# A two-layer graph network: PE-counted first sort, pipelined mix, single-tile aggregation, batched edge attention

### What does this kernel compute?

```python
# layer 0, graph: sum over edges, grouped by source node
support = x @ hamilton(weight)
agg = segment_sum(edge_weight[:, None] * support[col], row, n)
y = tanh(batchnorm(agg))
# layer 0, mix: linear attention, then a two-layer MLP
Q, K = elu(q) + 1, elu(k) + 1
msg = layernorm(((Q @ KV) / (Q @ K.sum(axis=1) + 1e-6)) @ Wm)
x = x + layernorm(relu(concat([x, msg]) @ W1) @ W2)
# layer 1, graph: attention over the edges that enter a node
z = x @ W_func.T
e = leaky_relu(concat([z[src], z[dst], w]) @ W_att.T)      # w: 64 features of the edge
alpha = segment_softmax(e, dst)
h = segment_sum(alpha * z[src], dst)
```

### Which lines change?

The first sort gets its counts from TensorE: VectorE writes all one-hots as BF16 in four instructions, TensorE sums them over the partitions with a triangular matrix, and the ranks of the first 64 columns are computed and released to the scatter ahead of the other 327; the second sort counts in the same way. The mix works on run n and run n+1 at once. In e0 a group is one tile (416 tiles in place of 448): one VectorE instruction compares eight tiles, ScalarE scales each by its weight, the gather reads its indices where the table lies, and the edge features are reduced by TensorE. In e1 a group is two tiles (440 in place of 512), eight tiles are a batch, the scores of a batch are shifted, masked and turned in one chain, the denominator is a column of ones of the gathered row, and one VectorE scan keeps the running maximum of a batch. The two loops of the edge stages and that of the mix are written out instead of hardware loops.

```diff
...
-GT0, GT1 = 2, 4
-EU = 16
-EU1 = 32
+GT0, GT1 = 1, 2
+TB0, RING0 = 8, 16
+TB = 8
+RING1 = 4
...
+            t_q(t, 0)
+            t_nd(t, 0)
+            t_m(t, 0)
+            t_q(t, 1)
+            for n in range(NR):
+                t_turned(t, n)
+                if n + 1 < NR:
+                    t_nd(t, n + 1)
+                t_hidden(t, n)
+                if n + 1 < NR:
+                    t_m(t, n + 1)
+                if n + 2 < NR:
+                    t_q(t, n + 2)
+                t_y(t, n)
+        def a_q(a, n):
...
+        def v_onehots(v, n):
+            first, end = PARTS[n]
+            w = end - first
+            v.tensor_tensor(oh[:, first:end, :], blkF[:, first:end].unsqueeze(2).broadcast_to([LANES, w, NT]),
+                            iota[:, 0:NT].unsqueeze(1).broadcast_to([LANES, w, NT]), ALU.is_equal
+                            ).then_inc(S("s_oh"), 1)
+        def t_lanes(t, sort):
+            for k, (first, end) in enumerate(CHUNKS):
+                t.wait_ge(S("s_oh"), sort * len(PARTS) + (end - 1) // PART + 1)
+                j = t.matmul(psum[0][:, 0:(end - first) * NT], upto[:, :],
+                             oh[:, first:end, :].rearrange("p c b -> p (c b)"),
+                             start=(k == 0), stop=(k == len(CHUNKS) - 1))
+            j.then_inc(S("s_lanes"), 1)
+            t.wait_ge(S("s_incl"), sort + 1)
+            t.matmul(psum[0][:, 0:NT], last[:, :], incl[:, :], start=True, stop=True).then_inc(S("s_sums"), 1)
...
+        def v_ranks(v, blocks_, first, end, carry=False):
+            at = slice(first, end)
+            for n, b in enumerate(blocks_):
+                v.tensor_tensor_scan(run[:, n, at], one_row[:, at], oh[:, at, b], offs[:, b:b + 1],
+                                     ALU.mult, ALU.subtract)
+            v.drain()
+            for n, b in enumerate(blocks_):
+                v.copy_predicated(pos[:, at], ohm[:, at, b], run[:, n, at])
+                if carry:
+                    v.tensor_copy(offs[:, b:b + 1], run[:, n, end - 1:end])
+                v.drain()
...
+        def p_edges0(p):
+            for t in range(T0):
+                u = t % RING0
+                if t >= RING0:
+                    p.wait_ge(S("e0_sum"), t - RING0 + 1)
+                    p.sem_inc(S("holds_waits"), 1)
+                p.indirect_dma_start(g0[:, u, :], None, tab0,
+                                     bass.IndirectOffsetOnAxis(ap=slots_[:, t, 1:2].bitcast(I32), axis=0)
+                                     ).then_inc(S(f"e0_in{u // 4}"), 16)
+        def v_cmp(v, b):
+            if b >= 2:
+                v.wait_ge(S("e0_sel"), TB0 * (b - 1))
+            v.tensor_tensor(cmp[:, b % 2, :].rearrange("p (k r) -> p k r", k=TB0),
+                            iota[:, 1:R + 1].unsqueeze(1).broadcast_to([128, TB0, R]),
+                            slots_[:, b * TB0:(b + 1) * TB0, 0].unsqueeze(2).broadcast_to([128, TB0, R]), ALU.is_equal
+                            ).then_inc(S("e0_cmp"), 1)
+        def a_sel(a, b):
+            a.wait_ge(S("e0_cmp"), b + 1)
+            for k in range(TB0):
+                t = b * TB0 + k
+                if t >= RING0:
+                    a.wait_ge(S("e0_sum"), t - RING0 + 1)
+                a.activation(sel[:, t % RING0, :], cmp[:, b % 2, k * R:(k + 1) * R], ACT.Identity,
+                             scale=slots_[:, t, 2:3]).then_inc(S("e0_sel"), 1)
+        def t_e0(t, b):
+            for k in range(TB0):
+                n = b * TB0 + k
+                if n >= 4:
+                    t.wait_ge(S("e0_acc"), n - 3)
+                t.wait_ge(S("e0_sel"), n + 1)
+                if n % 4 == 0:
+                    t.wait_ge(S(f"e0_in{n % RING0 // 4}"), 64 * (n // RING0 + 1))
+                t.matmul(psum[2 + n % 4][0:R, 0:D], sel[:, n % RING0, :], g0[:, n % RING0, :], start=True, stop=True
+                         ).then_inc(S("e0_sum"), 1)
...
+        def v_acc0(v, b):
+            blocks = load_blocks(gblk0, b * TB0, TB0)
+            for k in range(TB0):
+                n = b * TB0 + k
+                v.drain()
+                v.wait_ge(S("e0_sum"), n + 1)
+                a = turn(AGG[:, ds(blocks[k], 1), :])
+                v.tensor_tensor(a, a, psum[2 + n % 4][0:R, 0:D], ALU.add).then_inc(S("e0_acc"), 1)
...
+        def p_edges1(p):
+            for t in range(T1):
+                b = t // TB
+                if t % TB == 0 and b >= RING1:
+                    p.wait_ge(S("e1_sum"), GB * (b - RING1 + 1))
+                    p.sem_inc(S("holds_waits"), 1)
+                p.indirect_dma_start(g1[:, t % (RING1 * TB), :], None, tab1,
+                                     bass.IndirectOffsetOnAxis(ap=slots_[:, t, 1:2].bitcast(I32), axis=0)
+                                     ).then_inc(S(f"e1_in{b % RING1}"), 16)
+        def v1_far(v, b):
+            if b >= 2:
+                v.wait_ge(S("e1_x"), TB * (b - 1))
+            v.tensor_tensor(far[:, b % 2, :].rearrange("p (k r) -> p k r", k=TB),
+                            iota[:, 1:R + 1].unsqueeze(1).broadcast_to([128, TB, R]),
+                            slots_[:, b * TB:(b + 1) * TB, 0].unsqueeze(2).broadcast_to([128, TB, R]), ALU.not_equal)
+        def v1_scores(v, b):
+            first = b % RING1 * TB
+            v.wait_ge(S(f"e1_in{b % RING1}"), 16 * TB * (b // RING1 + 1))
+            v.tensor_tensor(gs[:, b % 2, :], g1[:, first:first + TB, D], slots_[:, b * TB:(b + 1) * TB, 2], ALU.add
+                            ).then_inc(S("e1_gs"), 1)
+        def v1_max(v, b):
+            for pair in range(2):
+                v.wait_ge(S("e1_dt"), 2 * b + pair + 1)
+                v.tensor_reduce(gmx[:, b % 2, 2 * pair:2 * pair + 2],
+                                scores(b, pair).rearrange("p (w e) -> p w e", w=2), AX_X, ALU.max)
+            v.drain()
+            g, q = slice(b * GB, (b + 1) * GB), b % 2
+            after = slice(b * GB + 1, (b + 1) * GB + 1)
+            v.tensor_tensor(gmx[:, q, :], gmx[:, q, :], dG[:, g], ALU.add)
+            v.drain()
+            v.scalar_tensor_tensor(lk[:, q, :], gmx[:, q, :], 0.01, gmx[:, q, :], ALU.mult, ALU.max)
+            v.drain()
+            v.tensor_tensor_scan(mrun[:, after], blk_new[:, g], lk[:, q, :], mrun[:, b * GB:b * GB + 1],
+                                 ALU.add, ALU.max)
+            v.drain()
+            v.tensor_tensor(fall[:, q, :], mrun[:, g], blk_new[:, g], ALU.add)
+            v.tensor_tensor(bsA[:, q, :], dG[:, g], mrun[:, after], ALU.subtract)
+            v.scalar_tensor_tensor(bsB[:, q, :], dG[:, g], 0.01, mrun[:, after], ALU.mult, ALU.subtract)
+            v.drain()
+            v.tensor_tensor(fall[:, q, :], fall[:, q, :], mrun[:, after], ALU.subtract).then_inc(S("e1_max"), 1)
+        def v1_prob(v, b):
+            for pair in range(2):
+                j = 2 * b + pair
+                v.wait_ge(S("e1_exp"), j + 1)
+                v.tensor_tensor(E1[:, j % 2, :], E1[:, j % 2, :], E2[:, j % 2, :], ALU.max).then_inc(S("e1_p"), 1)
+        def v1_acc(v, b, pair, blocks):
+            for w in range(2 * pair, 2 * pair + 2):
+                g = b * GB + w
+                v.drain()
+                v.wait_ge(S("e1_sum"), g + 1)
+                a = turn(AGGW[:, ds(blocks[w], 1), :])
+                v.scalar_tensor_tensor(a, a, rsc[:, b % 2, w:w + 1], psum[6 + g % 2][0:R, 0:ROW1], ALU.mult, ALU.add
+                                       ).then_inc(S("e1_acc"), 1)
...
+        def a1_scores(a, b):
+            q = b % 2
+            a.wait_ge(S("e1_gs"), b + 1)
+            if b >= 2:
+                a.wait_ge(S("e1_dt"), 2 * (b - 1))
+            for k in range(TB):
+                a.activation(xe[:, q, k, :], far[:, q, k * R:(k + 1) * R], ACT.Identity,
+                             bias=gs[:, q, k:k + 1], scale=-BIG).then_inc(S("e1_x"), 1)
+        def a1_exp(a, b):
+            q = b % 2
+            a.wait_ge(S("e1_max"), b + 1)
+            a.activation(rsc[:, q, :], fall[:, q, :], ACT.Exp)
+            for pair in range(2):
+                j = 2 * b + pair
+                if j >= 2:
+                    a.wait_ge(S("e1_pt"), j - 1)
+                for w in range(2):
+                    at = slice(w * GS, (w + 1) * GS)
+                    u = 2 * pair + w
+                    a.activation(E1[:, j % 2, at], scores(b, pair)[:, at], ACT.Exp, bias=bsA[:, q, u:u + 1])
+                    k = a.activation(E2[:, j % 2, at], scores(b, pair)[:, at], ACT.Exp, bias=bsB[:, q, u:u + 1],
+                                     scale=0.01)
+                k.then_inc(S("e1_exp"), 1)
+        def a1_turned(a, b):
+            for pair in range(2):
+                j = 2 * b + pair
+                a.wait_ge(S("e1_pt"), j + 1)
+                if j >= 2:
+                    a.wait_ge(S("e1_sum"), 2 * (j - 1))
+                a.copy(Ps[:, j % 2, :, :], psum[4 + j % 2][:, :].rearrange("p (k r) -> p k r", k=2 * GT1)[:, :, 0:R]
```

(201 more changed lines are left out.)

690 lines of the change are left out of this document (294 added, 396 removed).

### Where does the old version spend its time?

One profiled execution on the slowest core, in us unless ns is written; L12 is line 12 of the kernel. 1 busy time (PEld: TensorE's weight loads), 2 busy tenths in 40 slices (PEclk: granted clock), 3 DMA queues, 4 the chain that ended last, 5 costly groups with the idle time before them and its releaser, 6 DMA issues.

```text
span 3331.4 us, 40723 instructions
## 1 busy us (share of the span) xinstructions
PE 2118.3 (64%) x8676; PEld 1613.4 (48%) x8676; DVE 1631.8 (49%) x4659; ACT 846.4 (25%) x2219; POOL 2020.5 (61%) x2046
## 2 busy tenths in 40 slices
PE   0586766455544554379918867777776663699970
PEld 0354544333333333257715556666665533588860
DVE  6643344355567634310054447777775774300107
ACT  0231221000000002012204445656554401122220
POOL 0577777677777778756656767777776410244430
PEclk9988788666666655589958879999998885699995
DMA  5010000344444551033210034333449700266662
GB/s 147 16 25 2 1 1 2 102 128 129 128 127 127 113 48 29 17 118 111 83 45 18 19 80 104 103 103 102 103 98 77 57 7 32 89 195 199 190 153 109
DMA packets 144994, 277.88 MB, mean 83 GB/s; under 512 B 58182, under 2 KB 75309, under 8 KB 143791
## 3 DMA queue, kind: packets, MB, share of 16 engines
q0 software_dynamic: 81856, 157.04, 22.1%
q1 hardware_dynamic: 61784, 113.88, 10.8%
q10 hardware_dynamic: 1300, 6.40, 0.5%
HBM read 240.59 MB, written 36.58 MB: 83 GB/s over the span
## 4 chain that ended last, share of the span: by engine, by line
PE 30%; POOL 19%; DVE 15%; issue 13%; DVEq 10%; DMA 9%; ACT 2%; POOLq 2%; ACTq 0%; SPq 0%; PEldq 0%
POOL slot L705 16%; PE bank L1151 8%; PE bank L1161 8%; DMA SCR<-tab,gi 7%; PE bank L794 6%; POOL SCR L769 3%; DVEq L1516 2%; DVE WD L1581 2%; POOLq L224 2%; DVE SCR L1510 2%; DVE SCR L1552 1%; PE bank L1362 1%; DVEq L662 1%; PE bank L1367 1%; DMA SCR<-yt 1%
## 5 line engine op out<-in xcount | busy, mean ns | idle before, releaser
L769 POOL DMA_INDIRECT SCR<-tab,gi x960 | 934.1, 973 | 343.0 <-issue 257.3
L705 POOL DMA_INDIRECT slot<-rec,place x782 | 807.6, 1033 | 348.5 <-issue 237.7
L794 PE MATMUL bank<-SCR 128*125 128x256 f32 x896 | 307.6, 507 | 299.9 <-DVE SCR L776 212.2
L794 PEld LDWEIGHTS bank<-SCR 128*125 128x125 f32 x896 | 216.5, 253 | 390.1 <-DVE SCR L776 258.4
L1209 DVE TENSOR_TENSOR xnT<-bank,xnT 128x256 f32<-128x256 f32 x112 | 47.5, 424 | 562.3 <-PE bank L1161 562.3
L1607 PE MATMUL bank<-SCR,WD 128*125 128x256 f32 x1024 | 273.6, 413 | 36.7 <-ACT WD L1595 35.9
L1151 PE MATMUL bank<-xnT,SCR 128*128 128x256 f32 (+1 forms) x896 | 276.8, 464 | 22.5 <-ACT xnT L1183 12.9
L1161 PE MATMUL bank<-SCR 128*128 128x256 f32 x1152 | 261.0, 383 | 18.5 <-ACT SCR L1190 18.5
L1151 PEld LDWEIGHTS bank<-xnT,SCR 128*128 128x128 f32 x896 | 233.4, 322 | 60.2 <-issue 31.8
L1113 POOL DMA_INDIRECT yt<-xnT,toX x112 | 111.1, 992 | 233.3 <-DVE xnT L1209 202.8
L1161 PEld LDWEIGHTS bank<-SCR 128*128 128x128 f32 x1152 | 215.0, 190 | 59.2 <-ACT SCR L1190 23.2
(11 more groups left out here) (277 smaller groups left out, 3580.8 us busy)
## 6 DMA issues: line engine op xcount, KB each, us to landing
SCR<-in_L_ffn_w SPq DMA_DIRECT2D x80, 512.0 KB
SCR<-in_L_ffn_w SPq DMA_DIRECT2D x16, 1024.0 KB
SCR<-tab,gi POOLq DMA_INDIRECT x960, 2.8
slot<-rec,place POOLq DMA_INDIRECT x782
XN<-in_edge_attr SPq DMA_DIRECT2D x48, 256.0 KB, 3.0
hrow<-SCR SPq DMA_DIRECT2D x10, 625.0 KB
SCR<-yt ACTq DMA_DIRECT2D x10, 625.0 KB
xnT<-in_L_ffn_b SPq DMA_DIRECT2D x48, 128.0 KB
```

The source lines that it names most:

```text
L705: p.indirect_dma_start(table, bass.IndirectOffsetOnAxis(ap=place[0:lanes, c:c + 1], axis=0), rec[0:lanes, c, :], None).then_inc(S(f"sent{q ...
L769: p.indirect_dma_start(dst[:, u, :], None, table, bass.IndirectOffsetOnAxis(ap=gi[:, u:u + 1], axis=0)).then_inc(S(f"e_g{w}"), 16)
L794: t.matmul(psum[2 + w % 4][0:R, 0:D], s0[:, u, :], g0[:, u, :], start=(k == 0), stop=(k == GT0 - 1)).then_inc(S("e0_sum"), 1)
```

### How fast was the old version?

| | us |
|---|---|
| time, median of 3 (lowest to highest) | 3331.02 (3326.91 to 3331.58) |
| profiled execution, its own time / its span | 3333.19 / 3331.4 |
| busy: PE, DVE, ACT, POOL | 2118.3, 1631.8, 846.4, 2020.5 |
| first scatter of records starts | 109.8 |
| first / last gather of an edge tile starts | 626.1 / 2627.0 |
| 782 scatters, mean of one | 1.033 |
| 960 gathers, mean of one | 0.973 |

### Did it help?

The kernel now needs 3.2% less time.

The changed kernel takes 3221.53 us (median of 4 runs, 3221.08 to 3222.44) against 3329.03 us before (4 runs). The ratio is 0.9677, with a 95% interval of 0.966 to 0.9694: 107.5 us less. The profiled execution has a span of 3220.5 us, 110.9 us less than before.

| event (us from the start) | before | after | gained so far |
|---|---|---|---|
| first scatter of a record | 109.8 | 53.9 | |
| first gather of e0 | 626.1 | 578.8 | 47.3 |
| first scatter of the second sort | 1197.8 | 1152.2 | 45.6 |
| first gather of e1 | 1944.4 | 1899.6 | 44.8 |
| first product behind e1 | 2670.2 | 2561.9 | 108.3 |

What follows compares the result with a forecast made beforehand. The prediction took four stretches to wait for GpSimd, which issues one indirect DMA per column or tile, three of them shortened by the change. Its terms, 50 + 36 + 50 - 5 = 131 us, gave 3200 us, range 3110 to 3285.

Steps and rivals of the forecast that it cites:

- The earlier first scatter: First sort: scatter starts near 55 us instead of 109.8 us, counting only with the faster mix; about 50 us gained.
- The first edge stage: e0: stays bound by gathers at 1.275 us; 32 fewer save 41 us, less some 5 us for pauses; 36 us gained.
- Attention: e1: 440 tiles for 512 removes mostly slow padding, 90 us or more; serial chain gives some 55 us back; net 50 us.
- The second sort's scatter: Second sort: its scatter starts later, costing about 5 us.

Runs made afterwards that it cites:

- e0: Not a run: the kernel's first edge stage, between the first and second sorts' scatters; 571.7 us before the change, 573.4 us after.
- e1: Not a run: the kernel's second edge stage, the attention, after the second sort's scatter; 725.8 us before the change, 662.3 us after.

### Why the forecast held, and which of its terms failed

The forecast was 3200 us (3110 to 3285), 131 us less than before; measured were 3221.5 us, 107.5 us less (110.9 us by the two traces). The number came near in part by luck: one of its four terms failed by 38 us, and another gave 13.5 us more than said.

**The earlier first scatter: forecast 50 us, measured 47.3 us, right.** The forecast was that GpSimd's 391 scatters decide when the first edge stage begins, that they would start near 55 us in place of 109.8 us, and that this counts only because the mix gets faster as well. They started at 53.9 us, and the first gather came 47.3 us earlier. With the old mix put back, the scatter still ended at 570.9 us but GpSimd then stood idle for 34.81 us, the first gather came 26.9 us later than in the changed kernel and the execution was 32.8 us longer; with the scatter held until all columns were ranked, the first gather came 31.5 us later and the kernel took 3256.5 us. Both halves are needed. One reading was off without harm: the scatter of the kernel before ended at 618.2 us, not 602 us, 2.3 us behind the mix. And 55.9 us of earlier start became 47.3 us because the scatters ran 9 us longer beside the ranking of the later columns.

**The first edge stage: forecast 36 us less, measured 1.7 us more. This step failed.** It said that 32 fewer gathers are worth 41 us, less 5 us for pauses, because the stage stays bound by gathers at 1.275 us. The stage stayed bound by them, but each took longer: from first to last start, 415 intervals of 1.350 us. The gather instruction itself grew from 0.971 to 1.045 us, 31 us over 416 tiles, and GpSimd then waited 12.2 us for the last edge scores before the second scatter: 41 - 31 - 12 = -2 us. The cause of most of the 31 us is shown. The new code compares eight tiles in one VectorE instruction that reads two operands from SBUF for 1.2 us, and 37 gathers that began while it ran ended 0.81 to 0.83 us after its end. With it written as eight comparisons against a scalar column, the gathers that ran beside the comparisons alone had a mean of 0.97 us in place of 1.25 us, the mean of all gathers fell to 0.997 us and the last one started 20.2 us earlier. The remaining 11 us were not isolated; the trace has gathers of up to 3.45 us beside the second sort's one-hot instructions, and of about 1.5 us beside its predicated copies. The Trainium skill, SBUF — State Buffer, section "Who interferes with whom", states that a VectorE instruction with two SBUF inputs contends with a GpSimd instruction that reads SBUF, and that one with at most one such input, outside the two-port modes, does not; the traces agree for these two comparisons, with gathers of 1.25 us against 0.97 us in the mean. The forecast counted VectorE's load (about half) and not what its instructions do to GpSimd's.

**Attention: forecast 50 us less, measured 63.5 us less, right in mechanism, with the padding mis-sized.** The forecast set the removal of 72 tiles, nearly all padding that fetches row 0 and is therefore slow, at 90 us or more, against 55 us for a serial chain of 11 to 12 us for eight tiles where the gathers alone need 10.2 us. Its own sum does not close: 90 less 55 is 35, and its 50 takes 105 us for the padding, a figure it did not derive. Putting the 72 tiles back lengthened the stage from 662.3 to 780.8 us, by 118.5 us, and made the kernel slightly slower than before (3345.6 us, ratio 1.0029): removing padding is the main cause of the gain in this stage. With the same 512 tiles the old code took 725.8 us, so the new code costs 55.0 us, and 118.5 less 55.0 is the 63.5 us of the traces. The chain measured 11.38 us for eight tiles, inside the forecast. So the new attention code is slower per tile, and wins only by its fewer tiles.

One reading behind this term was wrong. It took 2 us for each of the last 80 gathers, but they started within 127 us, 1.59 us each; the rest of the 160 us was the work behind the last gather. That padding is slow because of its equal row numbers is shown in the kernel before: with different row numbers in the empty slots the landing of the last gathers fell from 16.1 to 2.8 us, the stage became 39 us shorter, and that kernel took 3296.3 us in place of 3333.3 us. But 72 tiles at the chain's pace make 102 of the 118.5 us: most of the gain is that there are fewer tiles, and an estimated 16 us that these were slow ones.

**The second sort's scatter: forecast 5 us later, measured 12.2 us of waiting**, counted above with the first edge stage. The edge scores in its records are written only behind the stage's last tile.

**The main cause of the measured 107.5 us** is thus the pair of an earlier first scatter (47.3 us, which needs the faster mix) and fewer padding tiles in attention (118.5 us, of which the longer chain takes back 55.0 us). The single-tile aggregation of the first edge stage added nothing, since what its 32 fewer gathers saved was lost to slower gathers and a later release.

### What carries over to other kernels?

When GpSimd issues one DMA per tile and that sets the pace, count its instructions, and then look at what VectorE runs beside it: merging eight small comparisons into one with two SBUF operands lengthened the stage by 19 us (573.4 us against 554.3 us). Empty tiles are not free, and cost most when all their slots carry index 0: round the tile count closely first, and give the empty slots different rows. A gain ahead of a barrier counts only as far as every engine arrives earlier; here it took two changes together.

### What did the runs show of the hardware?

A gather of 128 rows of 1032 bytes lands in 2.8 us when the rows differ and in about 16 us, with many in flight, when all are the same row; the DMA share is then 0.75 to 0.86 at 62 to 69 GB/s, against 0.43 at 101 GB/s for tiles of edges. A gather of GpSimd costs 0.95 us and 0.30 us of issue in the quiet parts of every kernel here, and up to 3.45 us beside one long VectorE instruction with two SBUF operands. The 37 gathers of the first edge stage that the 1.2 us comparison with two SBUF operands alone made longer all began while it ran and ended 0.81 to 0.83 us after it; those that began before it lasted 0.95 us. VectorE's additions with one operand in PSUM (0.42 us each) left the 202 gathers beside them alone at 0.94 to 0.95 us.

The granted TensorE clock of e1 was 0.97 before (2275 to 2500 us), nearly all of it at the upper level of 2.4 GHz, and 0.80 after (2280 to 2500 us), a mean of both levels. TensorE was busy for 174 of 225 us before and for 164 of 220 us after, now with a wait in every step, and the mean of one product's matmul grew from 412 to 491 ns. How much of the 11.38 us of a step that makes was not isolated.
